# Moving leaf operations of a tridiagonalisation off the vector engine and reordering the rest

**Trace summary.** One profiled execution on the slowest core, in us unless ns is written; L12 is line 12 of the kernel. 1 busy time (PEld: TensorE's weight loads), 2 busy tenths in 40 slices (PEclk: granted clock), 3 DMA queues, 4 the chain that ended last, 5 costly groups with the idle time before them and its releaser, 6 DMA issues.

```text
span 725.7 us, 13959 instructions; the slowest of 8 cores (724.3 to 725.7 us)
## 1 busy us (share of the span) xinstructions
PE 399.8 (55%) x2444; PEld 319.0 (44%) x2444; DVE 650.8 (90%) x4720; ACT 247.3 (34%) x965; POOL 280.1 (39%) x1166
## 2 busy tenths in 40 slices
PE   4992047776665544433323604671001299999996
PEld 3881036665555433322212503450001177787774
DVE  6788999999999999999998999999998668888883
ACT  1220013343434333333432214971000045554552
POOL 1661036666666655555555001331000024444332
PEclk9999999999999999999999999985555589999997
DMA  4000000000000000000000001330000002212121
GB/s 92 1 2 0 0 2 0 3 2 1 3 0 2 3 1 2 2 1 2 3 1 2 0 14 33 91 83 0 0 0 0 0 2 74 63 55 56 55 65 46
DMA packets 9404, 13.87 MB, mean 19 GB/s; under 512 B 2666, under 2 KB 3298, under 8 KB 9315
## 3 DMA queue, kind: packets, MB, share of 16 engines
q1 hardware_dynamic: 9315, 12.97, 6.8%
HBM read 9.03 MB, written 3.93 MB: 18 GB/s over the span
## 4 chain that ended last, share of the span: by engine, by line
DVE 51%; PE 23%; issue 18%; ACT 3%; DMA 2%; POOL 2%; POOLq 0%; DVEq 0%; ACTq 0%; SPq 0%
PE bank L2021 10%; DVE F L984 3%; DVE yv L951 3%; DVE bank L942 2%; DVE bank L972 2%; DVE bank L935 2%; PE bank L2086 2%; DMA xin<-in_x_dram 2%; DVE q L989 2%; DVE lf L773 2%; DVE qg L1003 2%; DVE nw L976 2%; DVE k L998 2%; DVE rv L960 1%; DVE Qs L540 1%
## 5 line engine op out<-in xcount | busy, mean ns | idle before, releaser
L1513 ACT ACTIVATE sq<-bank 119x1 f32<-119x1 f32 (+58 forms) x118 | 19.6, 166 | 255.4 <-PE bank L1888 255.4
L1896 PE MATMUL bank<-F,yv 119*119 119x2 f32 (+58 forms) x236 | 42.8, 250 | 104.0 <-DVE yv L951 102.5
L1896 PEld LDWEIGHTS bank<-F,yv 119*119 119x119 f32 (+58 forms) x236 | 32.5, 192 | 125.1 <-DVE yv L951 125.0
L1868 PE MATMUL bank<-C,F 118*118 118x118 f32 (+58 forms) x236 | 53.5, 322 | 34.4 <-DVE F L979 32.2
L1707 POOL TENSOR_TENSOR colp<-LQ,RPS 118x1 f32<-118x1 f32 (+58 forms) x117 | 21.8, 187 | 104.5 <-ACT RPS L1475 104.4
L1807 POOL TENSOR_TENSOR outL<-outA,outH 121x512 fp32r<-121x512 f32 x16 | 20.7, 1291 | 106.1 <-DVE outH L433 106.1
L1793 POOL TENSOR_TENSOR prn<-pr,rsum 128x512 f32<-128x512 f32 x32 | 33.2, 1057 | 55.9 <-DVE rsum L1423 55.9
L1868 PEld LDWEIGHTS bank<-C,F 118*118 118x118 f32 (+58 forms) x236 | 32.2, 190 | 44.5 <-DVE F L979 42.0
L1876 PE MATMUL bank<-C,F 118*118 118x118 f32 (+58 forms) x236 | 51.4, 313 | 0.0
L1892 PE MATMUL bank<-F,LQ 119*119 119x1 f32 (+58 forms) x236 | 40.5, 240 | 0.0
L1901 PE MATMUL bank<-C,cols 118*118 118x1 f32 (+58 forms) x234 | 40.2, 240 | 0.1
(11 more groups left out here) (596 smaller groups left out, 1724.7 us busy)
## 6 DMA issues: line engine op xcount, KB each, us to landing
xin<-in_x_dram SPq DMA_DIRECT2D x16, 240.0 KB, 2.8
xres<-in_x_dram SPq DMA_DIRECT2D x16, 240.0 KB, 3.4
out_dram<-res SPq DMA_DIRECT2D x16, 240.0 KB, 2.7
w_sb<-in_L_gnn_W_dram SPq DMA_DIRECT2D x2, 256.0 KB
C<-consts_dram SPq DMA_DIRECT2D x1, 326.0 KB, 4.0
gwb<-in_L_gnn_g_w_dram SPq DMA_DIRECT2D x1, 60.0 KB
thb<-in_L_gnn_th_w_dram SPq DMA_DIRECT2D x1, 60.0 KB
phb<-in_L_gnn_ph_w_dram SPq DMA_DIRECT2D x1, 60.0 KB
```

The costliest lines, as they stand in the source:

```text
L1868: mm(bank[0][0:n, 0:n], spread(F[0:n, 3 * k + 4:3 * k + 5], n), ident[0:n, 0:n], start=True, stop=True).then_inc(s_row, 1)
L1896: mm(bank[4][0:m, k:k + 129:128], spread(yv[0:m, k:k + 1], m), F[0:m, 3 * k + 2:3 * k + 4], start=True, stop=True).then_inc(s_dy, 1)
```

**Starting point.**

| what | before |
|---|---|
| time, median of 3 runs | 727.66 us (727.51 to 728.11) |
| the profiled execution: its own time | 727.55 us |
| its span, slowest core (core 3) | 725.7 us (cores 724.3 to 725.7) |
| VectorE busy in the span | 650.8 us, 90% |
| GpSimd busy | 280.1 us, 39% |
| ScalarE busy | 247.3 us, 34% |
| chain of work that ended last, VectorE's share | 51% |
| yv (line 951), start at step 16 and at the last step | 101.0 us and 393.8 us |
| line 675, two VectorE operations of 128 x 256 in the refinement | 424 ns each |

**Task.**

```python
degv = A.sum(axis=0) + A.sum(axis=1) - jnp.diagonal(A)
dinv = degv ** (-0.5)
Ln = dinv[:, None] * (jnp.diag(degv) - A) * dinv[None, :]     # 120 x 120
_, U = jnp.linalg.eigh(Ln)
agg = jnp.einsum('vn,bvd->bnd', U, features)                 # features: layer norm of x, then relu
h = jax.nn.relu(agg @ W1 + b1)
out = h @ W2 + b2
...                                                          # attention over channels, batch norm
return x + jnp.einsum('bnd,nv->bvd', z, U.T) + z             # x: 128 x 120 x 512
```

**Modification.** Four leaf operations leave VectorE: Ln goes to ScalarE, and the squares c2, the flag f (now "far") and X1 go to GpSimd. From step 16 on, the product k2 goes from VectorE to GpSimd, with the sign taken into q1 and q2. The scaled value e2s is dropped and its factor put into nf. Four leaf operands (cL, o2, rc2, Lk) lie in PSUM. On GpSimd, the product xsb is dropped: gam is made first and xms from it. The remaining leaf operations stand in other places, with rc2 moved to the next step. GpSimd has one wait more, on its own earlier update, and the refinement has one operation more, which adds 1e-37 ahead of a reciprocal.

```diff
@@ -30,9 +30,9 @@
 LEAF_AT = LEAF + 1
 
 
-SCHEDULE = (("Lk X2", "S", "rS", "A1", "Ln dp", "", "", "c", "cL c2", "Lmax e2", "t3 rE", "dlt"),
-            ("", "", "", "", "den", "", "", "rden", "ns", "o", "nf f o2", "thr X1 rc2"))
-LATE = ("Lk", "X2")
+SCHEDULE = (("", "rc2", "Lk", "X2", "S", "rS A1", "", "dp", "c", "", "cL", "e2 t3"),
+            ("", "rE", "dlt", "", "Lmax", "", "", "den", "rden", "ns nf", "o", "o2 thr"))
+LATE = ("rc2", "Lk", "X2")
 SWEEPS = 48
 
 TRIED_FIRST, TRIED, TRIED_LAST = 10, 16, 8
@@ -156,7 +156,6 @@
         xms = sb("xms", P, STEPS)
         colp = sb("colp", P, STEPS)
         cols = sb("cols", P, STEPS)
-        xsb = sb("xsb", P, STEPS)
         gam = sb("gam", P, STEPS)
         gr = sb("gr", P, STEPS)
         q1 = sb("q1", P, STEPS)
@@ -272,7 +271,8 @@
         s_rv = sem("reciprocals_ready")
         s_sb = sem("norm_reciprocal_ready")
         s_gr = sem("factors_ready")
-        s_xsb = sem("x_over_norm_ready")
+        s_q2 = sem("x_coefficient_sum_ready")
+        s_k2 = sem("x_coefficient_ready")
         s_xms = sem("x_factor_ready")
         s_colp = sem("column_half_updated")
         s_col = sem("column_updated")
@@ -295,6 +295,10 @@
         s_lr = sem("leaf_root_ready")
         s_leaf = sem("leaf_step")
         s_lm = sem("leaf_entry_before_last_ready")
+        s_ln = sem("leaf_normalised")
+        s_lc2 = sem("leaf_squares_ready")
+        s_lf = sem("leaf_far_ready")
+        s_lx = sem("leaf_near_part_ready")
         s_ld = sem("leaf_entries_multiplied")
         s_dp = sem("leaf_mean_ready")
         s_ns = sem("leaf_shift_ready")
@@ -362,7 +366,7 @@
         def column(v, n):
             return v.rearrange("(n o) -> n o", o=1)
 
-        t3_done = {}
+        rS_done, c_done, t3_done, nf_done = {}, {}, {}, {}
 
         @block.sync
         def _(sp):
@@ -673,7 +677,8 @@
                 by_run = RR[:, :, :].rearrange("p g b -> p (g b)").unsqueeze(1).broadcast_to([P, RUN + 1, 2 * RUNS])
                 ch.link(TT(PP[:, :, :], ZZ[:, 1:RUN + 2, :, 0], by_run, ALU.mult))
                 ch.link(STT(out=PP[:, :, :], in0=PP[:, :, :], scalar=0.0, in1=ZZ[:, 1:RUN + 2, :, 1], op0=ALU.add, op1=ALU.add))
-                ch.link(dve.reciprocal(rP[:, :, :], PP[:, :, :]))
+                ch.link(TS(rP[:, :, :], PP[:, :, :], 1e-37, None, ALU.add))
+                ch.link(dve.reciprocal(rP[:, :, :], rP[:, :, :]))
 
                 def side(t, g, lo_):
                     return t[:, lo_:lo_ + RUN, g * RUNS:(g + 1) * RUNS].rearrange("p i b -> p b i")
@@ -763,10 +768,11 @@
 
 
 
-            (S, Lmax, base, A1_, rS, dp, e2, t3, rE, d_l, dlt, sd, d_m, dd, root, den, rden, ns, lmin, e2s) = (
-                lf[:, 400 + i:401 + i] for i in range(20))
-            Ln, c_, cL, c2, o2, rc2, X1, X2, Lk, q1_, q2_, q3_ = (
-                lf[:, 48 + 16 * i:48 + 16 * i + LEAF] for i in range(12))
+            (S, Lmax, base, A1_, rS, dp, e2, t3, rE, d_l, dlt, sd, d_m, dd, root, den, rden, ns, lmin) = (
+                lf[:, 400 + i:401 + i] for i in range(19))
+            Ln, c_, c2, X1, X2, q1_, q2_, q3_ = (
+                lf[:, 48 + 16 * i:48 + 16 * i + LEAF] for i in range(8))
+            cL, o2, rc2, Lk = (bank[2][0:1, 128 + 16 * i:128 + 16 * i + LEAF] for i in range(4))
             LAM, W, L0 = (lf[:, 16 * i:16 * i + LEAF] for i in range(3))
 
             def dot2(to, acc, a, b, init=0.0):
@@ -796,7 +802,7 @@
             def leaf_step(name, s):
 
 
-                nf, f, thr = nF[:, s:s + 1], RW[:, 0, s:s + 1], RW[:, 1, s:s + 1]
+                nf, thr = nF[:, s:s + 1], RW[:, 1, s:s + 1]
                 o, o_was, L = o_(s), o_(s - 1), L_(s)
                 if name == "S" and s > 0:
                     after("X2")
@@ -804,32 +810,30 @@
                 elif name == "rS":
                     after("S")
                     did("rS", dve.reciprocal(rS, S))
+                    rS_done[s] = lc.n
                 elif name == "A1":
                     after("S")
                     did("A1", dot2(q3_, A1_, o_was, L))
                 elif name == "Lmax":
                     after("S")
                     did("Lmax", dve.tensor_reduce(Lmax, L, AX, ALU.max))
-                elif name == "Ln":
-                    after("rS")
-                    did("Ln", TT(Ln, L, wide(rS), ALU.mult))
                 elif name == "dp":
                     after("A1", "rS")
                     TT(dp, A1_, rS, ALU.mult).then_inc(s_dp, 1)
                 elif name == "c":
                     dve.wait_ge(s_dp, s + 1)
                     did("c", TT(c_, o_was, wide(dp), ALU.subtract))
+                    c_done[s] = lc.n
                 elif name == "cL":
-                    after("c", "Ln")
+                    after("c")
+                    dve.wait_ge(s_ln, s + 1)
                     did("cL", TT(cL, c_, Ln, ALU.mult))
-                elif name == "c2":
-                    after("c")
-                    did("c2", TT(c2, c_, c_, ALU.mult))
                 elif name == "e2":
                     after("cL")
                     did("e2", dot2(q1_, e2, cL, c_, init=1e-30))
                 elif name == "t3":
-                    after("cL", "c2")
+                    after("cL")
+                    dve.wait_ge(s_lc2, s + 1)
                     did("t3", dot2(q2_, t3, cL, c2))
                     t3_done[s] = lc.n
                 elif name == "rE":
@@ -858,21 +862,17 @@
                     did("rc2", dve.reciprocal(rc2, o2))
                 elif name == "nf":
                     dve.wait_ge(s_ld, s + 1)
-                    did("nf", TT(nf, dd, e2s, ALU.is_lt))
-                elif name == "f":
-                    dve.wait_ge(s_ld, s + 1)
-                    did("f", TT(f, dd, e2s, ALU.is_ge))
+                    did("nf", STT(out=nf, in0=dd, scalar=EPS ** 2, in1=e2, op0=ALU.mult, op1=ALU.is_lt))
+                    nf_done[s] = lc.n
                 elif name == "thr":
                     after("nf", "Lmax")
                     did("thr", TS(thr, nf, 1e30, Lmax, ALU.mult, ALU.add))
-                elif name == "X1":
-                    after("f")
-                    did("X1", TT(X1, c2, wide(f), ALU.mult))
                 elif name == "Lk":
                     after("thr")
                     did("Lk", STT(out=Lk, in0=L, scalar=thr, in1=Ln, op0=ALU.is_lt, op1=ALU.mult))
                 elif name == "X2":
-                    after("rc2", "X1", "nf")
+                    after("rc2", "nf")
+                    dve.wait_ge(s_lx, s + 1)
                     did("X2", STT(out=X2, in0=rc2, scalar=nf, in1=X1, op0=ALU.mult, op1=ALU.add))
 
             def leaf_part(k, i):
@@ -986,18 +986,24 @@
                 leaf_part(k, 7)
 
                 dve.wait_ge(s_rr, k + 1)
-                ch.mark(STT(out=q1[0:m, c], in0=SG[0:m, c], scalar=r11[0:m, c], in1=y1[0:m, c],
-                            op0=ALU.mult, op1=ALU.subtract))
-                leaf_part(k, 8)
-                ch.wait()
-                ch.mark(TT(q2[0:m, c], q1[0:m, c], nw[0:m, c], ALU.add))
-                leaf_part(k, 9)
-                ch.wait()
-
-                dve.wait_ge(s_gr, 2 * k + 2)
-                ch.mark(STT(out=k2[0:m, c], in0=q2[0:m, c], scalar=-1.0, in1=gr[0:m, c], op0=ALU.mult, op1=ALU.mult))
-                leaf_part(k, 10)
-                ch.wait()
+                if k >= LEAF_AT:
+                    ch.mark(STT(out=q1[0:m, c], in0=SG[0:m, c], scalar=r11[0:m, c], in1=y1[0:m, c],
+                                op0=ALU.mult, op1=ALU.subtract, reverse1=True))
+                    leaf_part(k, 8)
+                    ch.wait()
+                    TT(q2[0:m, c], q1[0:m, c], nw[0:m, c], ALU.subtract).then_inc(s_q2, 1)
+                    leaf_part(k, 9)
+                    leaf_part(k, 10)
+                    dve.wait_ge(s_k2, k - LEAF_AT + 1)
+                else:
+                    ch.mark(STT(out=q1[0:m, c], in0=SG[0:m, c], scalar=r11[0:m, c], in1=y1[0:m, c],
+                                op0=ALU.mult, op1=ALU.subtract))
+                    ch.wait()
+                    ch.mark(TT(q2[0:m, c], q1[0:m, c], nw[0:m, c], ALU.add))
+                    ch.wait()
+                    dve.wait_ge(s_gr, 2 * k + 2)
+                    ch.mark(STT(out=k2[0:m, c], in0=q2[0:m, c], scalar=-1.0, in1=gr[0:m, c], op0=ALU.mult, op1=ALU.mult))
+                    ch.wait()
 
                 dve.wait_ge(s_pg, k + 1)
                 STT(out=qg[0:n, c], in0=x_(k, n), scalar=k2[0:n, c], in1=F[0:n, 3 * k + 4:3 * k + 5],
@@ -1486,7 +1492,12 @@
             def scalar(i):
                 return lf[:, 400 + i:401 + i]
 
-            dp, e2, t3, d_l, dlt, sd, d_m, dd, root, e2s = (scalar(i) for i in (5, 6, 7, 9, 10, 11, 12, 13, 14, 19))
+            rS, e2, t3, d_l, dlt, sd, d_m, dd, root = (scalar(i) for i in (4, 6, 7, 9, 10, 11, 12, 13, 14))
+
+            def leaf_normal(s):
+
+                act.wait_ge(s_leaf, rS_done[s])
```

(45 more changed lines are left out.)

**Predicted.** The prediction took VectorE's order of issue, with the chain from yv to the next step's yv, to bound the kernel. Its terms, 29 - 8 - 1 - 1 = 19 us gained, gave 708 us, 8 times in 10 between 697 and 719.

**Outcome.** Slower: a run takes 2.5% more time than it did.

The changed kernel takes 746.01 us, median of 4 runs (745.81 to 746.70), beside 727.61 us for the kernel before on the same chip: a ratio of 1.0251, with a 95% interval of 1.0239 to 1.0263. It is 18.4 us slower. Its profiled execution has a span of 744.1 us on the slowest core.

The account below looks back on a forecast made before the run.

Parts of the forecast that it names:

- Where the change acts, VectorE's order of issue bounds the kernel.: Where the change acts, VectorE's issue order and the chain from yv to the next step's yv set the time.
- The freed and spread leaf operations give 29 us, since both steps come near the short one.: Sweep steps of 3.26 and 2.83 us near the short one; some 0.6 us a pair, 29 us over 48 pairs.
- xms comes up to 0.1 us later, part of it covered, and with k2 the hops cost 8 us.: From step 16 on, xms behind two products and k2 on GpSimd: 0.08 us a step over 102 steps, 8 us.
- q2 to qg through GpSimd takes 0.5 us, 0.15 us a step more.: k2 on GpSimd: 0.5 us from q2 to qg instead of 0.36, 0.15 us a step more where nothing fills it.
- In the first 16 steps, for which the prediction charged 1 us: Separate charge for the first 16 steps: 1 us lost.
- The refinement costs two operations of 0.42 us, 0.9 us.: In the refinement, two added operations of 0.42 us each, 0.9 us lost.
- The strongest way to the other side, both hops and the work ahead of GpSimd's update, 734 us.: Hops, squares and X1 lengthen every step 0.35 us, 35 us against 29 gained: 734 us; slower by over 0.2%: 0.07.

**Why the prediction was wrong.**

The main cause of the measured outcome, 18.4 us slower: two hops to GpSimd on the chain of the columns, the product k2 made there, and x's factor xms made behind rv from gam instead of from xsb. With both undone in the changed kernel (k2 on VectorE again, xms made from xsb again) it took 723.83 us instead of 746.01 us, and the kernel before took 727.90 us. With the product xsb put back alone it took 732.83 us, with k2 put back alone 736.56 us. The hops cost this in the order that the change chose: with both hops kept and only three leaf operations (S, rS, A1) moved behind x, the kernel took 733.43 us, since other work then stood in the waits. No run joins that order with the hops undone.

In what follows, yv, nw, x, q2 and qg are the VectorE operations of a step that wait for each other, in this order, and the first and second step are the two that carry one sweep of the leaf.

- *"Where the change acts, VectorE's order of issue bounds the kernel."* This fits the kernel before, where VectorE has 51% of the chain that ended last. But a bound by in-order issue with dependent columns is not a bound by the count of instructions: VectorE lost 292 instructions and the kernel lost 18.4 us.
- *The freed and spread leaf operations give 29 us, since both steps come near the short one.* This step failed in size. With both hops undone, the rest of the change gained 4.1 us (723.83 beside 727.90 us). There the second step did shrink, from 3.25 to 2.78 us on average, but the first grew from 2.62 to 2.99 us, most of it between yv and nw (0.82 to 1.16 us). The order alone, put into the kernel before, made it 6.8 us slower (734.68 us). The prediction took the new places for slots in which the columns wait anyway. The number of operations alone does not explain it: the kernel before had four leaf operations between yv and nw in the first step (rS, A1, Ln, dp), in 0.82 us. Of the five that stand there now (Lk, X2, S, rS, A1), S needs X2, and rS and A1 need S; S starts 0.35 us after X2, and nw stands behind them all. With S, rS and A1 moved behind x, both hops kept, yv to nw took 0.89 us.
- *xms comes up to 0.1 us later, part of it covered, and with k2 the hops cost 8 us.* This step failed too: the two cost 22.2 us. The dropped product made one instruction fewer on GpSimd and one more behind rv: xsb = SB times x could start while rv was being made, gam = SB times rv cannot. x came 0.165 us later in the second step. And the delay went on: GpSimd's matrix update, which stands behind xms, moved over the leaf sum A1 in the first step and stretched it from 158 to 264 ns on average, with nw behind it. Together 13.2 us. In the first 16 steps, for which the prediction charged 1 us, the dropped product cost nothing: yv of step 16 starts at 100.8 us, before at 101.0 us.
- *q2 to qg through GpSimd takes 0.5 us, 0.15 us a step more.* The hop itself was over-sized. In the last steps, which have no leaf operation, it takes 0.44 us instead of 0.36 us; the way back, put at 0.1 us, took 0.04 us (k2's end at 253.45 us to qg's start at 253.49 us). In the sweep steps it took 0.45 and 0.46 us, and with k2 alone put back on VectorE 0.39 and 0.49 us, so that a pair hardly paid for the hop. The cost was one place further: GpSimd works in order, the squares c2 stand behind k2, and the leaf sum t3 on VectorE waits for c2. With k2 back on VectorE, qg to the next step's yv fell by 0.17 us in the first step, 8 us over 48 sweeps. k2's move cost 9.45 us, most of it there.
- *The refinement costs two operations of 0.42 us, 0.9 us.* Here only the size was off: the two operations took 0.29 us each, and each put what stands behind it 0.33 us later, 0.67 us for both.
- *The strongest way to the other side, both hops and the work ahead of GpSimd's update, 734 us.* It named the hops, with a chance of 0.07, but neither of its sizes held: 35 us for them, where the hops cost 22.2 us, against a gain of 29 us, where the rest gave 4.1 us. That X1 and the squares stand ahead of GpSimd's update was not tested by itself; they stand there as well in the kernel with both hops undone, which is faster than the kernel before.

On A1, the Trainium skill, page "SBUF — State Buffer", section "Who interferes with whom", says that a VectorE instruction with two SBUF inputs contends with a GpSimd instruction that reads SBUF. The traces agree: A1 multiplies two rows in SBUF, and in 40 of the 48 sweeps of the changed kernel it starts 0.02 to 0.03 us into GpSimd's update and ends about 0.03 us after it, at any length of the update from 0.19 to 0.38 us; in the other eight it takes 0.14 to 0.15 us. In three of these eight it starts 0.02 us into the update too, but there the update took 0.41 to 0.43 us, where the next ones took 0.37 to 0.38 us. An instruction of the same kind with one row in PSUM was not held: t3 (cL in PSUM) started 0.01 to 0.04 us into a matrix update of GpSimd 26 times in the same trace and took 0.16 us each time. In the kernel before with the new order alone, where cL lies in SBUF, e2, which multiplies cL too, started 0.03 us into such an update once (302.64 us), took 0.25 us and ended 0.03 us after it. That it is the port is the page's reading; the traces show that the ends go together, and that a row in PSUM goes with not being held. No run changed A1's operands.

**What to carry to other kernels.**

An operation taken off a busy in-order engine pays only where that engine, at that place, is what the chain waits for; look at what the chain waits for there, not at the busy share. GpSimd's share of the chain that ended last is no price either: it was 16% in the changed kernel, 24% with the product xsb put back (13.2 us faster) and 4% with k2 put back (9.45 us faster). When two products are regrouped to save one, check which operand comes last: the saved product may have been the one that ran while the last operand was being made. And an operation moved to another in-order engine delays all that stands behind it there: follow the chain of that engine to the next thing that anyone waits for.

**What the runs showed of the hardware that was not expected.**

- A GpSimd product that waits for a VectorE result starts 0.08 us after its end for xsb, which waits for SB (in the kernel before, 251.51 to 251.59 us), and 0.08 us after q2's end for k2 (median of the changed kernel), but 0.14 us after rv's end for gam (in 117 of the 118 steps of the changed kernel). It goes with rv and not with gam: with both hops undone, xms waits for rv in gam's place and also starts no earlier than 0.14 us after it. The cause was not looked for.
- S, which waits for X2, starts 0.35 us after X2's start (251.49 to 251.84 us), where x starts 0.23 us after nw, of the same duration (252.37 to 252.60 us). S reads a row in PSUM and a row in SBUF, but that is not the reason: in the kernel before with the new order alone both rows lie in SBUF, and S starts 0.35 us after X2 there too (mean of 47). What makes the difference stays open.
